# GpSimd's program for the 144 expert tiles: written out in place of two loops, waits against constants

### Which function is being tuned?

```python
x = x + gnn(layernorm(x), adj, a0, a1, a2, a3)
h = layernorm(x)
probs = softmax(h @ gate_w + gate_b)
top_probs, top_idx = top_k(probs, 2)              # normalised to sum 1
out_e = (silu(h @ w1[e]) * (h @ w2[e])) @ w3[e]   # 128 -> 256 -> 128
x = x + sum over the two experts of top_prob * out_e
```

### What was edited?

The two calls of `tiles` for GpSimd are replaced by a plain loop in the generating program: all 144 tiles are written out, each with the constants of its turn and slot. The increments of `s_turn2` behind the waits go away, and with them the semaphore. Order and number of the transfers stay, and the other engines' programs as well.

```diff
-        s_turn2 = sem("s_turn2")
...
             def first_out(n, u, i, on):
                 for d in behind(u, i):
                     done(pool, s_y, n, u, -d)
-                    pool.sem_inc(s_turn2, 1)
                     at = (u - d) % S
                     for k in range(2):
                         pool.indirect_dma_start(
...
             def second_out(n, u, i, on):
                 for d in behind(u, i):
                     done(pool, s_y, n, u, -d)
-                    pool.sem_inc(s_turn2, 1)
                     at = (u - d) % S
...
-            tiles(pool, first_out, 0, 1)
-            tiles(pool, second_out, 1, 1)
+            for r, out_of in ((0, first_out), (1, second_out)):
+                for j in range(r * TILES, (r + 1) * TILES + 1):
+                    out_of(j // S, j % S, j - r * TILES, None)
```

### What does the profiler show before the change?

How to read it: one execution, slowest core, us unless ns; L and a number is a source line. 1 busy time by engine, 2 the same in 40 slices (tenths; PEclk the granted TensorE clock), 3 DMA queues, 4 the chain that set the end, 5 groups by cost and what they waited for, 6 DMA issues and landing times.

```text
span 870.3 us, 17726 instructions
## 1 busy us (share of the span) xinstructions
PE 732.5 (84%) x4422; PEld 591.0 (68%) x4423; DVE 503.5 (58%) x1706; ACT 415.1 (48%) x1011; POOL 516.4 (59%) x670
## 2 busy tenths in 40 slices
PE   4899999999999765796988887887889798888895
PEld 2465656565565544685867787886778687777795
DVE  3799999999999862544544453543334333323242
ACT  7999999999999311222222222222222222222221
POOL 3337777778787765464555544554555555555555
PEclk9999999999999967999999999998999999999898
DMA  5233545332321144775766555545866565655540
GB/s 158 73 110 115 158 124 154 96 105 81 105 82 41 33 149 146 204 223 191 234 204 196 183 190 173 181 144 152 242 212 193 181 201 184 190 180 191 181 155 8
DMA packets 127460, 133.26 MB, mean 153 GB/s; under 512 B 16362, under 2 KB 98545, under 8 KB 127378
## 3 DMA queue, kind: packets, MB, share of 16 engines
q1 hardware_dynamic: 107008, 94.66, 36.4%
q0 software_dynamic: 15616, 34.38, 11.6%
q10 hardware_dynamic: 4754, 3.25, 1.3%
HBM read 52.28 MB, written 41.19 MB: 107 GB/s over the span
## 4 chain that ended last, share of the span: by engine, by line
PE 41%; DVE 22%; issue 16%; another core or an unknown queue 11%; ACT 7%; POOL 1%; DVEq 1%; DMA 0%; ACTq 0%; POOLq 0%
PE psS L1260 22%; PE bank L1285 13%; DVE late L935 4%; PE bank L1275 4%; DVE stage L888 3%; DVE stats L819 3%; DVE bestix L911 2%; ACT late L691 2%; DVE late L951 1%; DVE X L1085 1%; ACT silu L738 1%; ACT h L720 1%; DVE best L907 1%; DVE late L970 1%
## 5 line engine op out<-in xcount | busy, mean ns | idle before, releaser
L1260 PE MATMUL psS<-X,late 128*128 128x256 f32 (+1 forms) x1280 | 260.0, 352 | 1.6 <-ACT X L743 1.0
L1260 PEld LDWEIGHTS psS<-X,late 128*128 128x128 f32 x1280 | 211.5, 203 | 20.9 <-ACT X L743 1.6
L738 ACT ACTIVATE silu<-psS 128x512 f32<-128x512 f32 x144 | 86.0, 597 | 282.4 <-remote 154.7
L1085 DVE TENSOR_TENSOR X<-silu,psS 128x512 f32<-128x512 f32 x144 | 98.8, 686 | 209.5 <-remote 121.8
L634 POOL DMA_INDIRECT second_list<-xin x144 | 142.2, 987 | 128.6 <-DVE xin L1094 90.9
L646 POOL DMA_INDIRECT out_dram<-xin x144 | 141.5, 983 | 120.8 <-DVE xin L1094 80.8
L1285 PE MATMUL bank<-wts,X 128*128 (+1 forms) x1152 | 167.0, 291 | 38.0 <-DVE X L1085 35.5
L1285 PEld LDWEIGHTS bank<-wts,X 128*128 128x128 f32 x1152 | 148.8, 201 | 47.4 <-issue 47.1
L584 POOL DMA_INDIRECT first_list<-stage,slot x128 | 127.8, 999 | 52.3 <-issue 40.3
L1094 DVE SCALAR_TENSOR_TENSOR xin<-bank,xin 128x128 f32<-128x128 f32 x288 | 87.6, 346 | 115.0 <-remote 72.6
L1168 PE MATMUL psS<-late,hT 128*128 128x512 f32 x256 | 117.9, 603 | 3.0 <-ACT late L691 2.8
(11 more groups left out here) (156 smaller groups left out, 825.9 us busy)
## 6 DMA issues: line engine op xcount, KB each, us to landing
late<-wts SPq DMA_DIRECT2D x160, 256.0 KB
xin<-second_list SPq DMA_DIRECT2D x48, 262.0 KB
X<-in_x_dram SPq DMA_DIRECT2D x32, 256.0 KB
late<-in_adj_dram SPq DMA_DIRECT2D x32, 256.0 KB
xin<-first_list SPq DMA_DIRECT2D x48, 134.0 KB
xin<-second_list SPq DMA_DIRECT2D x48, 131.0 KB
wts<-in_L_ffn_w_dram SPq DMA_DIRECT2D x48, 128.0 KB
xin<-first_list SPq DMA_DIRECT2D x48, 67.0 KB
```

Of the source, the lines that this page charges most:

```text
L738: nc.scalar.activation(silu[:, u % 2, :], psG[u % 2], ACT.Silu).then_inc(s_silu[u % TURNS], 1)
L1085: v.tensor_tensor(hid[:, u % HIDS, :], silu[:, u % 2, :], psU[u % 2], ALU.mult).then_inc(s_hid[u % TURNS], 1)
L1260: last = mm(out[:, c * W2 + rows.start:c * W2 + rows.stop], at[:, half * H + c * P:half * H + (c + 1) * P], xT[:, u % XTS, rows], start=Tr ...
```

### How long did it take before?

| | |
|---|---|
| median of 3 runs | 876.66 us (874.21 to 878.42) |
| the profiled execution: its time, its span | 872.08 us, 870.3 us |
| TensorE busy | 732.5 us (84%) |
| VectorE busy | 503.5 us (58%) |
| ScalarE busy | 415.1 us (48%) |
| GpSimd busy | 516.4 us (59%) |
| DMA traffic | 133.26 MB, mean 153 GB/s |

### What was predicted before the run?

The second stage was taken as a cycle through GpSimd's bursts and pauses. Increments -5.1 us, loops, constants and earlier transfers 0: 876.66 - 5.1 = 871.5 us, range 866.5 to 879.

### Faster or slower?

The edit saved 0.54% of the run time.

The kernel takes 870.96 us, median of 7 runs (868.33 to 875.39), beside 876.66 us before: a ratio of 0.9946 (95% interval 0.9919 to 0.9972), 0.54% less. A repetition on another occasion gave 0.9953 (0.9925 to 0.9980). The forecast was 871.5 us. The time came out as said.

A forecast was written before the change was run, and what follows sets the result against it.

The forecast's parts named there:

- What bounds the stage: Second stage, 144 tiles in some 530 us: a cycle of GpSimd burst, other engines going on, tile done, next burst.
- the hold: Second stage: GpSimd's transfers hold up other engines' signals, which are set free 1.0 to 1.5 us after its last descriptor.
- the stretch on GpSimd: At each second-stage pause, 0.87 to 0.88 us from the tile being done (VectorE's step) to GpSimd's first descriptor.
- 64 x 0.08 = 5.1 us, if each pause is on the cycle: Removing GpSimd's waiting increments saves 0.08 us at each of 64 pauses, 5.1 us in all.
- The loops cost 0: GpSimd's eight branches back and count instructions: removing them gains nothing; bounds 0 to 9.6 us.
- the transfer at 552.01: Just before the loop's end, a transfer after 1.21 us no semaphore explains; gave the loops' upper bound, 8 x 1.2 = 9.6 us.
- Hidden (0.35): Rival, second stage: TensorE is the bound and GpSimd's pauses set nothing; no change, 876.7 us; chance 0.35.
- pauses that stay at 172 us: Sign of the hidden case: GpSimd's pauses stay at 172 us in total although VectorE's step to descriptors takes 0.80 us.
- The wait at the transfer (0.03): Rival: the wait acts at the transfer, so 64 x (0.88 - 0.16) = 46 us go, 830 us; chance 0.03.
- Late instructions (0.07): Rival: instructions arrive late in the longer program, 1.5 us a stall; 881.2 us with three and nothing gained; chance 0.07.
- Earlier transfers: Slots free up to 0.08 us earlier, so SyncE loads earlier: nothing, hidden by SyncE's lead of twelve slots.
- constants: Constants for registers in GpSimd's tiles: nothing, as tiles already written out take 0.84 us from waiting instruction to descriptors.

The follow-up runs named there:

- sp_out2: Changed kernel, second pass's rows stored by SyncE's queue to consecutive rows (output wrong), each load issued four tiles after the store freeing its buffer: 0.9457 of before, 830.28 us.
- at_transfer: Changed kernel with the two bounds put once into registers, so no register move precedes a transfer and the transfer itself waits: 0.973 of before, 846.24 us.
- out_inc9: Changed kernel with nine increments of a semaphore nobody waits for between each wait and the first transfer: 1.0191 of before.
- half_wait: at_transfer with VectorE's first half of a tile signalled by its own semaphore, so the first transfer doesn't wait for the second half: 0.9618 of before, 844.16 us.
- event_wait: at_transfer with one increment put back between wait and transfer, so the wait stands on the increment; no register moves: 0.9899 and, repeated, 0.9940 of before.
- loop_event: Kernel before, loops and increments kept, with the two bounds put once into registers so only the register moves are gone: 0.9955 of before.
- out_inc: Changed kernel with its single increment put back at each tile, so only the loops are gone: 0.9973 and, repeated, 0.9990 of before.
- sp_out: Changed kernel, second pass's rows stored by SyncE's queue to consecutive rows (output wrong), SyncE waiting for each store's landing before loading: 1.0652 of before.
- y_first: half_wait with VectorE's step for the rows moved ahead of its product of the next tile and its norms: 0.9571 of before.

### Why was the prediction right, point by point?

**What bounds the stage** was read rightly. sp_out2 shows the hold to be GpSimd's, at_transfer and out_inc9 show the stretch on GpSimd to be on the path. The hold is the rule, not without exceptions: of 118 waits without a nameable releaser on VectorE and ScalarE in before's second stage, 77 end 0.9 to 1.8 us after GpSimd's last descriptor, 18 at another distance from it, and 23 while it is making descriptors. The share of busy time (TensorE 44 of 50 us) was the misleading view, as the prediction had it.

**The step "64 x 0.08 = 5.1 us, if each pause is on the cycle" was mis-sized.** The 0.08 us came off each pause, but a change of the release counts for about half; that this term came out near the measured total is luck. The number of pauses was right by luck as well: the 64 waits of the earlier trace rows are 54 starts of a tile, the stage's first start and nine second transfers of a tile, and the view puts eight further pauses down to "issue". Counted from the two engines' instructions, before has 62.

The kernels in one table. Release and number of pauses are counted over all starts of a tile over 0.7 us after the last transfer's end. The waits are what lies ahead of the release: from the last transfer's end to the end of VectorE's step (both halves of the tile), summed over all tiles that were done only after that end, however short the pause.

| kernel | release, us | waits in all, us (tiles) | pauses | pauses in all, us | ratio to before |
|---|---|---|---|---|---|
| half_wait | 0.02 | 150.6 (84) | 66 | 146.7 | 0.9618 |
| at_transfer | 0.28 | 139.7 (83) | 65 | 154.5 | 0.973 |
| after, twice | 0.81 | 126.1 (63), 123.4 (60) | 64, 60 | 177.6, 171.8 | 0.9946, 0.9953 |
| event_wait, twice | 0.82 | 118.1 (61), 121.7 (60) | 62, 61 | 169.1, 171.6 | 0.9899, 0.9940 |
| loop_event | 0.82 | 126.8 (61) | 61 | 176.7 | 0.9955 |
| before | 0.88 | 118.5 (62) | 62 | 172.9 | 1 |
| out_inc, twice | 0.88 | 123.1 (60), 118.4 (59) | 60, 61 | 176.1, 171.8 | 0.9973, 0.9990 |
| out_inc9 | 1.53 | 95.4 (52) | 64 | 187.9 | 1.0191 |

From half_wait to out_inc9 the release grows by 1.51 us and the time by 0.0573 x 870 = 50 us: 33 us for each us of release, where 64 pauses wholly on the path would give 64. The waits' column is where most of the other half goes: with a later release, more of the others' work is done before the descriptors start and hold them, so fewer tiles come late and their waits are shorter in sum. If the waits of before had stayed as they were, tile by tile (an estimate from before's trace), a release of 0.28 us would have shortened GpSimd's time between tiles by 39 us, and one of 1.53 us lengthened it by 53 us. It fell by 18 and grew by 16 us; of the 21 and 37 us that are missing, the waits' change makes 21 and 23. By this slope the change's 0.07 us are 2.3 us, an estimate that takes the slope to hold for so small a step; out_inc beside after measured 2.8, give or take 2.6.

**"The loops cost 0" is open.** The right total of some 5 us needs 2 us more, and both pairs that differ by the loops alone lean to 1.6 to 3 us, each about as large as its interval. It isn't what the transfer at 552.01 showed. That is the second transfer of the 57th tile, the 114th in all, and the same transfer is late in the written-out program:

```profile
553.05 0.98 POOL L632 DMA_INDIRECT second_list<-xin  x1 [1.64 <-issue]
```

In after's repetition it is 1.22 us. The 206th transfer, at no branch, behaves alike: 1.81 us in before, 0.78 in after and 1.81 in its repetition. So the row that bounded the loops at 9.6 us belonged to something else, which the runs don't name; in at_transfer neither transfer is late.

**Hidden (0.35)** was half right: about half of a change in the release is given back. What is left of the full 64 us for each us of release is 39 us on the way from before to at_transfer, and 26 us from before to out_inc9. Its mark, pauses that stay at 172 us, was a poor one, since it doesn't tell a pause that is covered from one that changes by less than the number of pauses makes it scatter (60 to 64 pauses of some 2.8 us).

**The wait at the transfer (0.03)** was rightly ruled out for this change by where the wait stood in the built program, and worth building on purpose: 0.53 us off each pause in place of the bound's 0.72 (the transfer began 0.28 us after the step, not the 0.16 of the earlier trace rows), for 2.2% below after. The Trainium skill, "Perfetto Trace Analysis", § DMA Instruction — SWDGE, with its queue behind the sequencer, describes what at_transfer shows with its 0.28 us; that a waiting instruction ahead of the transfer forfeits it is what event_wait adds.

**Late instructions (0.07)** did not decide. A start that the profile puts down to "issue" is mostly no late instruction: of before's nine over 0.7 us (10.6 us in all) eight come 0.87 to 0.88 us after VectorE's step, like every pause, and of after's eleven (14.9 us) nine come 0.79 to 1.10 us after it. What the longer program may have cost is small: at three pauses of after, and two of the repetition, the release is 0.3 us longer than at the others, in before at none. **Earlier transfers, constants** cost nothing that could be seen.

### What carries over to other kernels?

On GpSimd, let the transfer itself carry the wait: put what it needs (bounds, counts) in registers beforehand and leave no instruction between the wait and the transfer; here that was worth four times the change under study, and signalling the first half of a tile by itself another 1%. When a cost sits in a cycle, test its weight in both directions before multiplying it by the number of turns: here a delay and a gain counted for some 40 and 60 per cent. An experiment that moves work to another queue must be looked at for the wait that it puts there, before its time is read.

### What did the runs show of the hardware that was not expected?

- A software-made transfer that waits itself began 0.28 us after VectorE's step; with its wait on a register move or an increment just ahead, 0.81 to 0.88 us after it.
- With GpSimd's transfers gone, the waits without a nameable releaser on VectorE and ScalarE fell from 175 us in a window of 220 us to none (sp_out2), and TensorE went from 44.3 to 50.0 busy us of 50.
- A store of 256 rows by SyncE's queue held back the load that waited for its landing until 3.1 us after the store's issue, and with it all that stood behind on SyncE (sp_out).
- One transfer, the 114th, began 1.15 to 1.81 us after the end of the one before it instead of 0.30, in every kernel whose wait stands ahead of the transfer, with loops and without; in at_transfer, half_wait and y_first it was 0.6 us or less.
